# Softmax sums of the self-attention: taken by ScalarE with each exponential instead of by a VectorE reduction

### What is the reference?

```python
q1 = _heads(x @ q1_w.T); k1 = _heads(x @ k1_w.T)      # 16 heads of 32
q2 = _heads(x @ q2_w.T); k2 = _heads(x @ k2_w.T)
v = _heads(x @ v_w.T)
attn1 = jax.nn.softmax(jnp.einsum('bhqd,bhkd->bhqk', q1, k1) / scale, axis=-1)
attn2 = jax.nn.softmax(jnp.einsum('bhqd,bhkd->bhqk', q2, k2) / scale, axis=-1)
out = jnp.einsum('bhqk,bhkd->bhqd', attn1 - lam * attn2, v)
return out.transpose(0, 2, 1, 3).reshape(B, S, D_MODEL) @ o_w.T
```

### What does the change do?

Each exponential also hands out the sum of its row (`accum_out`), into one of two buffers ssum that alternate by step, as smax does. VectorE's reduction over prob is left out, and with it one step of VectorE's own semaphore chain (4 per sequence).

```diff
-            ssum = sb("ssum", [T, HG, 2])
+            ssum = [sb(f"ssum{k}", [T, HG, 2]) for k in range(2)]
...
                             ins = act.activation(prob[j % 2][:, r, s, :], score_ps[:, r, s * T:(s + 1) * T], ACT.Exp,
-                                                 bias=smax[j % 2][:, r, s:s + 1])
+                                                 bias=smax[j % 2][:, r, s:s + 1],
+                                                 accum_out=ssum[j % 2][:, r, s:s + 1])
...
                     dve.wait_ge(prob_exp, 4 * b + j + 1)
-                    chain(dve.tensor_reduce(ssum[:], p[:], AX.X, ALU.add))
-                    chain(dve.reciprocal(sinv[:], ssum[:]))
+                    chain(dve.reciprocal(sinv[:], ssum[j % 2][:]))
...
-                PER = NJ * 4 + 2 + 2 * (3 + 2)
+                PER = NJ * 3 + 2 + 2 * (3 + 2)
```

### What does the profiler show before the change?

One profiled execution on the slowest core, in us unless ns is written; L12 is line 12 of the kernel. 1 busy time (PEld: TensorE's weight loads), 2 busy tenths in 40 slices (PEclk: granted clock), 3 DMA queues, 4 the chain that ended last, 5 costly groups with the idle time before them and its releaser, 6 DMA issues.

```text
span 762.7 us, 13356 instructions
## 1 busy us (share of the span) xinstructions
PE 683.5 (90%) x5184; PEld 501.0 (66%) x5184; DVE 531.8 (70%) x891; ACT 356.2 (47%) x754; POOL 172.4 (23%) x157
## 2 busy tenths in 40 slices
PE   6998799999999999778999998989989899896953
PEld 5766688788787787336876756668566685663431
DVE  2888318978978988863547496795967959676574
ACT  2556526656656566552341536344363443625333
POOL 2220110110110770000043350623506235020110
PEclk9999999999999999899999999999999999998985
DMA  6888450110110211501010100101001010000000
GB/s 208 296 312 296 155 199 10 41 42 1 41 40 0 81 42 54 223 1 42 1 43 1 42 1 3 40 1 54 1 13 42 1 54 1 13 1 13 0 12 24
DMA packets 16998, 46.65 MB, mean 61 GB/s; under 512 B 3078, under 2 KB 9139, under 8 KB 15795
## 3 DMA queue, kind: packets, MB, share of 16 engines
q1 hardware_dynamic: 11506, 30.99, 11.6%
q0 software_dynamic: 5440, 14.95, 6.8%
HBM read 41.79 MB, written 4.15 MB: 60 GB/s over the span
## 4 chain that ended last, share of the span: by engine, by line
PE 25%; DVE 24%; ACT 2%; issue 2%; POOL 0%; DVEq 0%
PE ring L1308 4%; PE ring L1274 4%; PE s_ps L1241 3%; PE ring L1264 2%; PE s_ps L1236 2%; PE ring L1292 2%; DVE xprob L1524 2%; DVE q_r L1500 2%; PE ring L1205 2%; DVE w_in L86 2%; DVE hq L91 2%; DVE up L1532 1%; DVE w_in L1532 1%; DVE mask L1506 1%; PE ring L1211 1%
## 5 line engine op out<-in xcount | busy, mean ns | idle before, releaser
L709 PEld LDWEIGHTS proj_ps<-x_t,w_in 128*128 128x128 f32 x1024 | 119.3, 194 | 8.7 <-issue 8.5
L709 PE MATMUL proj_ps<-x_t,w_in 128*128 128x112 f32 x1024 | 120.7, 277 | 1.9 <-PEq L298 1.9
L1274 PE MATMUL ring<-w_in,oc_t 128*112 128x512 f32 x256 | 111.2, 592 | 0.0
L233 POOL DMA_INDIRECT rows_kv<-key_table,row_idx x64 | 63.3, 989 | 163.6 <-PE ring L1264 146.1
L1274 PEld LDWEIGHTS ring<-w_in,oc_t 128*112 128x112 f32 x256 | 45.1, 177 | 60.7 <-issue 60.5
L870 ACT ACTIVATE prob<-score_ps,smax 112x112 f32<-112x112 f32 x256 | 66.1, 370 | 27.4 <-DVE smax L958 26.3
L958 DVE TENSOR_REDUCE smax<-score_ps 112x8 f32<-112x896 f32 x32 | 34.8, 1088 | 42.4 <-PE score_ps L724 42.3
L1152 POOL TENSOR_TENSOR w_in<-w_in,up 112x1024 f32<-112x1024 f32 (+1 forms) x14 | 29.0, 2091 | 94.0 <-ACT w_in L1421 94.0
L523 PE MATMUL key_ps<-wkvx,ctx_uq 128*125 128x256 f32 x192 | 47.7, 410 | 0.7 <-ACT wkvx L436 0.7
L122 POOL COPY order_c<-order 128x1 int32 (+1 forms) x11 | 3.4, 305 | 192.5 <-ACT gu_summ L144 133.8
L860 ACT ACTIVATE qk<-proj_ps 128x448 f32<-128x448 f32 x32 | 17.7, 554 | 56.2 <-PE proj_ps L709 56.2
(11 more groups left out here) (196 smaller groups left out, 1430.8 us busy)
## 6 DMA issues: line engine op xcount, KB each, us to landing
ctx_uq<-in_ctx_t SPq DMA_DIRECT2D x8, 750.0 KB, 8.7
w_in<-in_w_in SPq DMA_DIRECT2D x5, 1024.0 KB, 11.6
w_in<-in_w_o SPq DMA_DIRECT2D x1, 4096.0 KB, 13.9
raw<-in_w_down POOLq DMA_DIRECT2D x4, 704.0 KB, 8.5
key_table<-key_rows SPq DMA_DIRECT2D x8, 281.2 KB
x_t<-in_x_t SPq DMA_DIRECT2D x8, 224.0 KB, 4.0
x_all<-in_x SPq DMA_DIRECT2D x1, 1792.0 KB, 9.4
out<-x_all SPq DMA_DIRECT2D x8, 224.0 KB, 2.2
```

The source lines that it names most:

```text
L233: pool.indirect_dma_start(rows_kv[half][:, t, :], None, table[:], bass.IndirectOffsetOnAxis(row_idx[:, b * NT + t:b * NT + t + 1], 0))\
L709: mm = pe.matmul(proj_ps[:, bank, j * T:(j + 1) * T], w_in[:, m, c, j * P:(j + 1) * P], x_t[half][:, c, :], start=(c == 0), stop=(c == DC ...
L1274: mm = pe.matmul(r[0:T, :], oc_t[:, h].rearrange("p g q -> p (g q)"), wvo[:, h, :], start=(h == 0), stop=(h == NH - 1))
```

### How long did it take before?

| | before |
|---|---|
| median of 3 runs, us | 762.38 (760.15 to 764.4) |
| the profiled execution's own time, us | 765.49 |
| its span, us | 762.7 |
| PE busy over the span | 683.5 us (90%) |
| DVE busy | 531.8 us (70%) |
| ACT busy | 356.2 us (47%) |
| POOL busy | 172.4 us (23%) |
| 225 to 250 us: PE, DVE, ACT busy | 24.88, 20.94, 14.78 us |
| 118 to 320 us: PE waited for the exponentials | 3.1 us, 3 times |
| 118 to 320 us: PE waited for att | 0.9 us, 2 times |

### What was expected?

TensorE was taken to set the pace, with ScalarE bearing the cost: 7.5 us at the copy into o_t, 3.5 us after the fourth groups, some 5 less 1 us in the last sequence, 15 us in all; 777 us, between 766 and 795.

### What happened to the run time?

Change in run time: +1.1%.

| us | before | with the change |
|---|---|---|
| median of the runs (4 each) | 761.84 (760.15 to 764.4) | 769.63 (768.25 to 773.46) |
| ratio to before | | 1.0107, 95% interval 1.0061 to 1.0154 |
| the profiled execution's own time | 765.49 | 769.55 |
| its span, mean granted clock | 762.7, 0.957 | 767.1, 0.962 |

The kernel is slower by 1.07%, 7.8 us in the medians. The two profiled spans lie only 4.4 us apart: the execution profiled before ran at a lower mean clock (0.957, as a share of TensorE's full clock) than the one after, so totals of these two traces are not a fair pair, and I compare stretches that ran at full clock in both.

A forecast was written before the change was run, and what follows sets the result against it.

The forecast's parts named there:

- TensorE sets the pace: From about 110 to 330 us, TensorE is busy nearly every microsecond mid-stage and waits for almost nothing; VectorE has room.
- taking 34 us off VectorE: 32 sums of 1.08 us, 34.4 us in all, leave VectorE; at most 1 to 2 us of that comes back.
- The cost of a sum on ScalarE: Each exponential costs between nothing and 0.32 us more; estimate 0.17 us, 1.4 us for a group of eight.
- the upper bound: Per exponential on ScalarE: 0.11 us of lost overlap plus a small operation of 0.21 us, 0.32 us.
- The copy into o_t: After the second group ScalarE works without a gap to this copy: 1.3 us for each of six sequences, 7.5 us.
- The slack of 0.1 us: Between the end of the copy into o_t, 232.52 us, and TensorE's output projection starting on it, 232.66 us.
- The fourth group: After it ScalarE idles only 0.88 us before the copy to qk: 0.5 us for each of seven sequences.
- the term of 3.5 us: The fourth group's total over seven sequences, ahead of the copy to qk on which the next scores wait.
- The last sequence: TensorE already waits for exponentials there (1.17 us), so most of four groups shows: some 5 us, less 1 us.
- VectorE's 1 us: In the last sequence, VectorE's relief gives back 1 us of the some 5 us lost.
- the forecast 15 us: The predicted slowdown of the whole kernel, the sum of the terms, giving 777 us.
- a chance of 0.12: The probability given to the same time; faster was given 0.05 and slower 0.83.

### Why was the prediction right in direction and too large in size?

The main cause of the measured 7.8 us (1.07%, 769.63 against 761.84) is on ScalarE: handing out a sum makes a second instruction of each exponential, which lengthens each group of eight by 0.73 us (from 1.91 to 2.64). In six of the eight sequences the second group stands ahead of ScalarE's copy into o_t, for which TensorE's output projection waits, and passes this on to TensorE whole. From the first scores of the second sequence to those of the eighth ("the middle") the kernel takes 173.76 us instead of 169.49: 4.27 us. The first and last sequence give another 0.9 and 1.9 us, 7.1 us together.

- That TensorE sets the pace and that taking 34 us off VectorE is worth at most 1 to 2 us: right. With no sums at all the kernel took 760.53 us (0.9986 of before, interval 0.9968 to 1.0003), and the stretches of the trace where VectorE was waited for were shorter by 0.8 us. With the sums handed out but VectorE still summing as well it took 767.99 us: the loss is there without the relief too.
- The cost of a sum on ScalarE was put at 0.17 us, in the middle between nothing and 0.32 us. It measured 0.091 us. This is the term that was mis-sized, and all that stood on it: the upper bound assumed that the overlap of neighbours is lost. It isn't: the read-out lasts 0.217 us, but starts before the exponential is done and the next exponential starts before it is done. The group before was also read too long: 2.06 us includes the end of the last exponential, which overlaps with the next work; from start to next start it was 1.91 us.
- The copy into o_t was to cost 1.3 us in each of six sequences, 7.5 us. The place and the count were right: TensorE waits for it six times, 0.84 to 0.92 us. With sums handed out only in the second step of each sequence the middle of the stage kept its whole loss (173.74 us against 169.49); with the other three steps alone it was 169.38. The size was 0.71 us each, 4.3 us in all. The slack of 0.1 us wasn't there: with the copy moved ahead of two others in the kernel before, the projection started 0.28 us earlier after the scores and the middle was 2.21 us shorter, so the added 0.73 us showed in full.
- The fourth group was to cost 0.5 us in each of seven sequences, because 1.4 us was more than the slack of 0.88 us. With 0.73 us it fits into the slack (0.15 us of idle time was left), and the term of 3.5 us is nothing.
- The last sequence was to give 5 us less 1 us. It gave 1.9: the mechanism held (its waits for the exponentials grew by 0.73 and 0.93 us, and a third wait behind them by 0.72 us), with half the size. VectorE's 1 us is 0.3 us here and 0.5 us in the first sequence. The first sequence, which the prediction left out, gave 0.9 us.

So the direction, the engine and the place were as argued; the forecast 15 us became 7.8 us since the price of one read-out was nearly twice too high. With 0.091 us the same sum gives 0.73 x 6 + 0 + 0.73 x 4 - 1 = 6.3 us, against 7.1 us in the traces. The measured 769.63 us lies near the low end of the stated range, 766 to 795. Whoever calls everything under 2% the same gets the outcome that was given a chance of 0.12.

The times alone settle less than the traces. With the copy into o_t moved ahead in the changed kernel, 4 us of the 4.27 us came back in the middle, and 2.2 us of these the move gives without the change too: with the copy first in both, the change costs 2.5 us in the middle. Yet the time was 767.69 us, 0.75% above before, at a mean granted clock of 0.9565 against 0.9623. Corrected by the clocks of the runs (a fit over 82 executions, 0.66 us of span for each us of clock lost) 2.1 us are left (standard error 0.7), and 3 us were to be left, 0.3 in the middle and 2.8 in the first and last sequence, which the move doesn't touch. In the one trace of that kernel TensorE's clock fell to half for some 10 us in the last sequence and made one step 2.6 us longer than in the trace of the changed kernel. That this is where the rest went is a calculation and one trace, and what lowered the clock stays open.

### What carries over to other kernels?

Moving a reduction into the engine that produces its input can win only where others wait for the engine relieved; here it moved work from an engine with room to one whose chain of instructions ended at a waited-for copy. Price a small instruction by the distance between starts, with and without it, not by its own duration: 0.217 us in the record was 0.091 us in the time. Where one engine's queue runs without a gap up to a hand-over, count its slack as zero, even if the list of waits shows none. And when a reordering takes an effect away, make the same reordering in the kernel before: here half of what it won belonged to the order and not to the change.

### What did the runs show of the hardware?

An exponential of 112x112 with its sum handed out is two records on ScalarE, ACTIVATE and ACTIVATION_READ_ACCUMULATOR (0.19 to 0.24 us each). Their starts lie 0.23 to 0.25 us apart, and the next ACTIVATE starts 0.09 to 0.10 us after the read-out does.

The Trainium skill, "ScalarE: Activation LUTs", section "What ACT_TABLE_LOAD costs", says that back-to-back ACTIVATEs overlap by about 93 ns. The trace before shows somewhat more here: exponentials of 0.37 us that start 0.239 us apart overlap by 0.13 us. The overlap stays where the read-outs stand in between.

TensorE's mean granted clock differed between executions of one kernel by about 0.01 (0.956 to 0.966 with both kinds of sums). At 0.66 us for each us lost, the price fitted over the runs of this case, that is 5 us of span: more than most of the effects studied here. In the last sequence of the stage it fell to 0.50, the lower of its two levels (1.2 GHz), in seven of eight traces, for 3 to 10 us at a time; 16 matmuls for the scores, 0.66 us at full clock, took 1.10 us there. Ahead of each fall TensorE had been waiting for ScalarE's exponentials or copies; in the eighth trace, of the kernel with no sums, it waited too (1.18 and 1.76 us) and the clock stayed full.
